# Routing of the third mixture in one block over all 24 token tiles

## The chip, the cores and the metric

The kernel runs on one core of a Trainium2 chip. The metric is the device time of one execution in microseconds, the median of three runs; lower is better. Nothing is shared with other cores.

## What is computed

The program is a whole audio tower: a patch projection, an LSTM, three attention or state-space layers and four feed-forward layers, three of which are mixtures of experts. The change is in the last mixture (the "third mixture", tile names `route_*`, `dispatch_*`, `experts_*` and `gather_*` in the profile near the end). Of the reference it is this:

```python
# x is (64, 45, 128): 2880 tokens; E = 8 experts, TOP_K = 1
router_logits = xf @ Wr + br
topk_logits, topk_idx = jax.lax.top_k(router_logits, 1)
topk_gates = jax.nn.softmax(topk_logits, axis=1)      # one value: always 1
for e in range(E):
    h = jax.nn.relu(xf @ W1[e] + b1[e])
    oe = h @ W2[e] + b2[e]
    out = out + jnp.where((idx == e)[:, None], gate * oe, 0.0)
```

The kernel does not run each expert on each token. It chooses an expert for each token, gives the token a row ("slot") in a buffer in DRAM sorted by expert, in blocks of 128 rows that each belong to one expert, scatters the tokens there, runs the experts block by block, and gathers the results back.

## The kernel before

Tokens stand as columns: `k.n` is 128 x 2880. They are cut into NLC = 6 chunks of LC = 480 columns and NTT = 24 tiles of TT = 120 tokens (QT = 4 tiles to a chunk). The third mixture is `relu_moe`, which runs four blocks one after another: `choose_experts`, `dispatch`, `block_experts`, `gather`. Each block begins and ends with a barrier of all engines (`Core.block`, L79 and L80): no engine starts the next one before the last engine has left the one before. GpSimd also counts up each of the block's semaphores before it. All waits are written out by hand with semaphores, and each engine runs its own list in order.

`choose_experts` (L2229): GpSimd makes constants; then TensorE, ScalarE and VectorE go through the six chunks in a loop. TensorE makes logits of a chunk (L2281, 8 x 480), ScalarE adds the bias on the way out of PSUM (L2314), TensorE turns the four tiles (L2287), VectorE takes them from PSUM (L2335), finds the best expert of each tile (L2338, L2341) and writes a one-hot row of 8 per token (`s.both`, L2357). There is one buffer of each kind, and the loop of TensorE waits for the chunk's own logits before it turns them. After the loop 24 matmuls with a matrix of ones sum the tokens of each expert (L2291). From the counts VectorE and TensorE make the first row of each expert (L2364 to L2373) and the owner of each block (L2377 to L2384, `s.table`, read by the next stage but one).

`dispatch` (L2387): again a loop over six chunks. ScalarE copies a chunk of `k.n` (L2461), TensorE turns its four tiles (L2429) and counts, for each tile q of the chunk, the tokens of the same expert before each token: a matmul with a triangle (`s.lower`, L2434), one with ones for each earlier tile of the chunk (L2436), and one that adds `s.first` (L2438); then the chunk's own totals (L2440). VectorE takes the turned tokens (L2477), picks the count (L2481), moves `s.first` on (L2483) and writes the slots (L2485, L2487). GpSimd scatters the chunk's four tiles, one indirect DMA of 120 rows each (L2412), and at the end waits for all 24 to land. TensorE waits for `first_moved` of the chunk before.

`block_experts` (L2501) begins with the loads of rows and weights (L2561, L2536), and does 16 groups of two blocks; its first layer is L2598. `gather` (L2719) fetches the rows by `s.slot`. Neither is changed.

The second mixture (`swiglu_moe`, L2868) does its routing without loops and with two buffers; its rows serve below as nearest ones. It has 64 experts and six choices to a token.

Of the kernel before, what the change touches and what calls it, by code (L numbers as in the profile page):

```python
# [8 lines left out]
I32 = mybir.dt.int32  # L9
# [2219 lines left out]
def choose_experts(nc, k, name, Wr, br, s):  # L2229
# [4 lines left out]
    E, TOP, soft = s.E, s.TOP, br is None  # L2234
    spans = -(-s.blocks // TT)
    with Core(nc, name) as c:
        wr, bias = c.sb("wr", [P, E]), c.sb("bias", [E, 1])
        iota_i = c.sb("iota_i", [TT, E], I32)
        fill_i, fill = c.sb("fill_i", [TT, MOST_BLOCKS], I32), c.sb("fill", [TT, MOST_BLOCKS])
        number_i, number = c.sb("number_i", [TT, spans], I32), c.sb("number", [TT, spans])  # L2240
        yield [(wr[:], Wr)] + ([] if soft else [(bias[:], br.rearrange("(e o) -> e o", o=1))])
        lt = c.sb("lt", [E, LC])
        prob = c.sb("prob", [TT, QT, E])
        peak, total, total_r = (c.sb(n, [TT, QT]) for n in ("peak", "total", "total_r"))
        best, besti = c.sb("best", [TT, QT, 8]), c.sb("besti", [TT, QT, 8], U32)
        bestf = c.sb("bestf", [TT, QT, TOP])
        oh = c.sb("oh", [TT, QT, TOP, E])
# [4 lines left out]
        lt_ps, lg_ps = c.ps("lt_ps", [E, BANK]), c.ps("lg_ps", [TT, QT, E])  # L2252
        row_ps, tot_ps = c.ps("row_ps", [TT, BANK]), c.ps("tot_ps", [TT, BANK])
        passed = c.sem("passed")
        const_ready, lt_done, lt_ready, turned, chunk_read, exp_in, exp_out, chosen, counted = (
            c.sem(n) for n in ("const_ready", "lt_done", "lt_ready", "turned", "chunk_read",
                               "exp_in", "exp_out", "chosen", "counted"))
        taken_ready, taken_turned, takenT_ready, first_done, owner_ready, owner_turned = (
            c.sem(n) for n in ("taken_ready", "taken_turned", "takenT_ready", "first_done", "owner_ready", "owner_turned"))
        block = c.block()  # L2260

        @block.gpsimd
# [12 lines left out]

        @block.tensor
        def _(pe):
            pe.wait_ge(const_ready, 2)
            with pe.Fori(0, NLC) as i:
                pe.wait_ge(lt_ready, i + 1)  # L2280
                pe.matmul(lt_ps[:, 0:LC], wr[:], k.n[:, ts(i, LC)], start=True, stop=True).then_inc(lt_done, 1)  # L2281
                pe.wait_ge(lt_ready, i + 2)

                pe.wait_ge(chunk_read, i + 1)
                pe.sem_inc(passed, 1)
                for q in range(QT):
                    mm = pe.transpose(lg_ps[:, q, :], lt[:, q * TT:(q + 1) * TT], k.ident[0:E, 0:E])  # L2287
                mm.then_inc(turned, 1)
            pe.wait_ge(chosen, 2)
            for j in range(NTT):  # L2290
                mm = pe.matmul(tot_ps[:, 0:E], k.ones[0:TT, 0:TT], s.both[:, j, :], start=(j == 0), stop=(j == NTT - 1))  # L2291
            mm.then_inc(counted, 1)

            pe.wait_ge(taken_ready, 2)
            pe.transpose(lt_ps[:, 0:TT], taken[:], k.ident[0:TT, 0:TT]).then_inc(taken_turned, 1)
            pe.wait_ge(takenT_ready, 2)
            pe.matmul(tot_ps[:, 0:E], takenT[:], s.lower[0:E, 0:E], start=True, stop=True).then_inc(first_done, 1)
            pe.wait_ge(owner_ready, 2)
            for w in range(spans):
                mm = pe.matmul(row_ps[0:1, w * TT:(w + 1) * TT], owner[:, w:w + 1], k.ident[0:TT, 0:TT], start=True, stop=True)  # L2300
# [3 lines left out]
        def _(act):  # L2304
            act.activation(peak[:, 0:1], k.eps[0:TT, 0:1], ACT.Exp)
            with act.Fori(0, NLC) as i:
                act.wait_ge(turned, i + 1)
                act.wait_ge(lt_done, i + 2)
                if soft:
                    act.copy(lt[:], lt_ps[:, 0:LC]).then_inc(lt_ready, 1)  # L2310
                    act.wait_ge(exp_in, i + 2)
                    act.activation(prob[:], prob[:], ACT.Exp).then_inc(exp_out, 1)
                else:
                    act.activation(lt[:], lt_ps[:, 0:LC], ACT.Identity, bias=bias[:, 0:1]).then_inc(lt_ready, 1)  # L2314

        @block.vector
        def _(dve):
            dve.wait_ge(const_ready, 2)
            wide = lambda x: x.unsqueeze(2).to_broadcast([TT, QT, E])
            with dve.Fori(0, NLC) as i:  # L2320
                dve.wait_ge(turned, i + 2)
                if soft:
                    dve.tensor_reduce(peak[:], lg_ps[:], AX_X, ALU.max)
                    dve.drain()
                    dve.tensor_tensor(prob[:], lg_ps[:], wide(peak[:]), ALU.subtract)
                    dve.drain().then_inc(chunk_read, 1)
                    dve.drain().then_inc(exp_in, 1)
                    dve.wait_ge(exp_out, i + 2)
                    dve.tensor_reduce(total[:], prob[:], AX_X, ALU.add)
                    dve.drain()  # L2330
                    dve.reciprocal(total_r[:], total[:])
                    dve.drain()
                    dve.tensor_tensor(prob[:], prob[:], wide(total_r[:]), ALU.mult)
                else:
                    dve.tensor_copy(prob[:], lg_ps[:]).then_inc(chunk_read, 1)  # L2335
                dve.drain()
                for q in range(QT):
                    dve.max(best[:, q, :], prob[:, q, :])  # L2338
                dve.drain()
                for q in range(QT):  # L2340
                    dve.max_index(besti[:, q, :], best[:, q, :], prob[:, q, :])  # L2341
                if soft:
                    dve.tensor_reduce(total[:], best[:, :, 0:TOP], AX_X, ALU.add)
                    dve.drain()
                    dve.reciprocal(total_r[:], total[:])
                dve.drain()
                dve.tensor_copy(bestf[:], besti[:, :, 0:TOP])
                dve.drain()
                dve.tensor_copy(s.expert[:, ts(i, QT), :], bestf[:])
                if soft:  # L2350
                    dve.tensor_tensor(s.gate[:, ts(i, QT), :], best[:, :, 0:TOP],
                                      total_r[:].unsqueeze(2).to_broadcast([TT, QT, TOP]), ALU.mult)
                for q in range(QT):
                    dve.tensor_tensor(oh[:, q, :, :], s.iota[:].unsqueeze(1).to_broadcast([TT, TOP, E]),
                                      bestf[:, q, :].unsqueeze(2).to_broadcast([TT, TOP, E]), ALU.is_equal)
                dve.drain()
                dve.tensor_reduce(s.both[:, ts(i, QT), :], oh[:].rearrange("p q t e -> p q e t"), AX_X, ALU.add)  # L2357
                dve.drain()
            dve.drain().then_inc(chosen, 1)
            dve.wait_ge(counted, 2)  # L2360
            dve.tensor_copy(count[:], tot_ps[:, 0:E])
            dve.drain()

# [6 lines left out]
            dve.tensor_copy(takenT[:], lt_ps[:, 0:TT]).then_inc(takenT_ready, 1)  # L2370
            dve.wait_ge(first_done, 2)
            dve.tensor_tensor(end[:], taken[:], tot_ps[:, 0:E], ALU.add)
            dve.tensor_scalar(s.first[:], tot_ps[:, 0:E], float(P), None, ALU.mult)  # L2373
            dve.drain()

# [8 lines left out]
            dve.tensor_copy(s.table[:], row_ps[0:1, 0:s.blocks])  # L2384


def dispatch(nc, k, name, s, slots_in, shared=None):  # L2387

    E, TOP = s.E, s.TOP
    SH = shared.shape[0] if shared is not None else 0  # L2390
    with Core(nc, name) as c:
        oh = c.sb("oh", [TT, QT, TOP, E])
        slot = c.sb("slot", [TT, QT, TOP])
        xc = c.sb("xc", [P, LC])
        w = c.sb("w", [P, max(SH, 1), 3 * P])
        act_g, hid = ([c.sb(f"{n}{e}", [P, LC]) for e in range(2)] for n in ("act_g", "hid"))
        g_ps, u_ps = ([c.ps(f"{n}{e}", [P, BANK]) for e in range(2)] for n in ("g_ps", "u_ps"))
        y_ps = c.ps("y_ps", [P, BANK])
# [1068 lines left out]
```

## Time and profile before

| | us |
|---|---|
| median of three runs | 2268.26 (2264.14 to 2271.6) |
| the profiled execution, its own time | 2271.12 |
| span of the profiled execution | 2269.6 |
| choice of the third mixture, first instruction to last | 2030.75 to 2068.75 |
| places and scatter (`dispatch`) | 2070.34 to 2129.55 |
| first load of the experts | 2135.03 |
| experts, up to the first gather | 2135.03 to about 2231 |

Over the whole span TensorE is busy 74%, VectorE 40%, ScalarE 32%, GpSimd 26%. These are means over some thirty stages that follow each other through barriers, so what the third mixture's routing is worth can only be read from its own stretch of the trace: which engine works there, who waits for whom, and what its last event is.

### The profile page before, as it was taken

Reading aid. Unit: us, or ns where it says so; the run is one execution under the profiler, and the core shown is the slowest. Engines: PE = TensorE matmul, PEld = TensorE weight load, DVE = VectorE, ACT = ScalarE, POOL = GpSimd, SP = SyncE. Lnnn points to the kernel's source line nnn. Section 1 sums busy time; section 2 is a strip of 40 time slices with the busy share of each in tenths; the row PEclk is TensorE's granted clock in tenths of the full one; section 3 lists DMA queues with packets and bytes.
Section 4 is the critical chain, followed back from the end, with each engine's and each line's share of the span. In section 5 each row is a group of like instructions: output and inputs, shape, how many; then the busy total and the mean of one; then the engine's idle time right before and its main releaser. Section 6 shows DMA issues by size and latency. Waiting matters only on the chain. (4 is left out here: it accounts for less than half of the span.)

```text
span 2269.6 us, 36516 instructions
## 1 busy us (share of the span) xinstructions
PE 1670.2 (74%) x11025; PEld 1179.1 (52%) x11025; DVE 919.2 (40%) x2442; ACT 717.1 (32%) x1792; POOL 595.1 (26%) x717
## 2 busy tenths in 40 slices
PE   3699997185798638997349457877887668977693
PEld 2355554032365338997226344776873224646682
DVE  1156663656254431221857564322551312642000
ACT  0345553023554303443021201222223234640151
POOL 0000000001010171222810077732734710211324
PEclk8789997596855758999559658998998878555596
DMA  1390000240000217775100013999992100000382
GB/s 39 98 276 1 2 1 10 81 134 1 5 2 1 63 29 202 228 227 149 43 11 1 8 43 91 345 322 287 342 323 66 45 11 1 2 1 9 107 263 73
DMA packets 252807, 223.73 MB, mean 99 GB/s; under 512 B 26179, under 2 KB 230693, under 8 KB 252568
## 3 DMA queue, kind: packets, MB, share of 16 engines
q1 hardware_dynamic: 184242, 149.49, 22.1%
q0 software_dynamic: 19712, 40.01, 5.6%
q10 hardware_dynamic: 48704, 32.38, 4.6%
q8 instruction: 77, 1.26, 0.2%
q14 instruction: 72, 0.59, 0.1%
HBM read 165.26 MB, written 57.44 MB: 98 GB/s over the span
## 5 line engine op out<-in xcount | busy, mean ns | idle before, releaser
L3112 PE MATMUL moe2x_bank<-moe2x_xT,moe2x_w 128*128 128x128 f32 x1056 | 140.2, 289 | 45.3 <-issue 42.9
L2978 POOL DMA_INDIRECT slots_in<-moe2x_xtok,moe2x_slot x144 | 150.1, 1042 | 84.0 <-issue 84.0
L3112 PEld LDWEIGHTS moe2x_bank<-moe2x_xT,moe2x_w 128*128 128x128 f32 x1056 | 129.5, 200 | 54.5 <-issue 40.2
L1820 PE MATMUL expert_y_ps<-expert_w,expert_hid 128*90 128x128 f32 x1024 | 123.5, 274 | 0.0
L1852 ACT ACTIVATE expert_hid<-expert_hid_ps,moe_b1T 128x180 f32<-128x180 f32 x256 | 84.2, 411 | 121.7 <-PE expert_hid_ps L1808 121.7
L1820 PEld LDWEIGHTS expert_y_ps<-expert_w,expert_hid 128*90 128x90 f32 x1024 | 114.4, 160 | 0.1
L3335 DVE COPY moe2x_xT<-moe2x_bank 128x512 f32<-128x512 f32 x66 | 45.6, 691 | 159.9 <-PE moe2x_bank L3100 159.7
L567 POOL TENSOR_TENSOR h<-h,lstm_h1T 128x64 f32<-128x64 f32 x45 | 20.9, 465 | 338.3 <-DVE lstm_h1T L543 338.3
L282 ACT ACT_TABLE_LOAD x12 | 15.4, 1283 | 287.6 <-PEq L80 287.6
L2988 POOL DMA_INDIRECT moe_got<-slots_out,moe_slot_back x72 | 77.6, 1078 | 91.0 <-DMA slots_out<-moe2x_y 69.3
L2836 POOL DMA_INDIRECT moe_got<-slots_out,moe_slot_back x72 | 77.5, 1077 | 83.2 <-SPq L60 61.6
L1808 PE MATMUL expert_hid_ps<-expert_xT,expert_w 128*128 128x180 f32 x512 | 91.4, 323 | 2.2 <-DMA expert_w<-in_L_ffn_w 1.8
L3192 ACT ACTIVATE moe2x_act_g<-moe2x_bank 128x512 f32<-128x512 f32 x66 | 39.4, 597 | 158.8 <-PE moe2x_bank L3112 154.8
L1900 POOL DMA_DIRECT2D slots_out<-expert_y x64 | 43.8, 684 | 174.5 <-DVE expert_y L1875 174.5
L3122 PE MATMUL moe2x_bank<-moe2x_w,moe2x_hid 128*128 128x128 f32 x528 | 73.2, 283 | 13.8 <-DVE moe2x_hid L3342 13.5
L1808 PEld LDWEIGHTS expert_hid_ps<-expert_xT,expert_w 128*128 128x128 f32 x512 | 80.1, 195 | 2.7 <-issue 2.0
L1057 PE MATMUL sink_y<-sink_gated,sink_ew 128*128 128x480 f32 x96 | 40.8, 585 | 52.6 <-DVE sink_gated L1120 52.4
L3122 PEld LDWEIGHTS moe2x_bank<-moe2x_w,moe2x_hid 128*128 128x128 f32 x528 | 66.6, 198 | 16.2 <-DVE moe2x_hid L3342 15.9
L239 PE MATMUL ln_xc<-h,centre 128*128 128x480 f32 x84 | 51.7, 739 | 23.0 <-PEq L80 23.0
L387 PE MATMUL lstm_zA<-lstm_u,lstm_h0T 128*64 128x384 f32 x352 | 67.8, 507 | 0.0
L1875 DVE TENSOR_TENSOR expert_y<-expert_y_ps,moe_b_wide 90x256 f32<-90x256 f32 x64 | 26.9, 421 | 99.9 <-PE expert_y_ps L1820 99.9
L262 DVE TENSOR_TENSOR n<-ln_xc,ln_inv 128x480 f32<-128x480 f32 x42 | 27.6, 658 | 92.0 <-ACT ln_inv L305 92.0
(568 smaller groups left out, 3851.7 us busy)
## 6 DMA issues: line engine op xcount, KB each, us to landing
moe2x_w<-in_L_ffn_W SPq DMA_DIRECT2D x198, 192.0 KB
expert_w<-in_L_ffn_w SPq DMA_DIRECT2D x128, 256.0 KB
slots_in<-zeros SPq DMA_DIRECT2D x1, 16896.0 KB, 61.8
moe2x_rows<-slots_in SPq DMA_DIRECT2D x66, 256.0 KB, 5.4
slots_out<-moe2x_y ACTq DMA_DIRECT2D x66, 256.0 KB, 5.2
moe2x_w<-in_L_ffn_W ACTq DMA_DIRECT2D x66, 192.0 KB, 5.2
sink_gates<-gate_rows SPq DMA_DIRECT2D x6, 1920.0 KB, 8.2
experts_w<-in_L_ffn_W SPq DMA_DIRECT2D x16, 514.0 KB
```

Source lines behind the costliest of these rows:

```text
L239: pe.matmul(xc[:, i, 0:LC], k.centre[:], src[:, ts(lo + i, LC)], start=True, stop=True).then_inc(centred, 1)
L387: mm = pe.matmul(zA[halves[e], 0:3 * P].rearrange("b (g u) -> b g u", g=3), h0T[:, q, :], u0[:, q, 0:3, e, :], start=False, stop=(q == H0 ...
L1808: mm = pe.matmul(hid_ps[p][f // 2][:, (f % 2) * CAP:(f % 2 + 1) * CAP], w1[g][:, f * P:(f + 1) * P], xT[p][:], start=True, stop=True)
L1820: mm = pe.matmul(out, hid[p][:, f, s * HC:(s + 1) * HC], w2[g][:, f, :], start=(f == 0), stop=(f == HID - 1))
L1852: act.activation(hid[p][:, f, :], hid_ps[p][f // 2][:, (f % 2) * CAP:(f % 2 + 1) * CAP], ACT.Gelu_apprx_tanh, bias=b1T[:, f, ts(e, 1)])
L1900: pool.dma_start(slots_out[ts(e, CAP), :].rearrange("(s p) d -> p s d", p=HC), y[p][:]).then_inc(y_out[p], 16)
L2836: pool.indirect_dma_start(out=self.got[at % self.GOT][:, t, :], out_offset=None, in_=self.source, in_offset=bass.IndirectOffsetOnAxis(ap=s ...
L2978: pool.indirect_dma_start(out=slots_in, out_offset=bass.IndirectOffsetOnAxis(ap=slot[:, j, t:t + 1], axis=0), in_=xtok[:, j, :], in_offset ...
L2988: pool.indirect_dma_start(out=got[j % GOT][:, t, :], out_offset=None, in_=slots_out[h], in_offset=bass.IndirectOffsetOnAxis(ap=slot_back[: ...
L3112: mm = pe.matmul(up_ps[p][f][:, b * P:(b + 1) * P], w[r][:, b, f * P:(f + 1) * P], xT[p][:, b * P:(b + 1) * P], start=True, stop=True)
L3122: mm = pe.matmul(y_ps[p][:, b * P:(b + 1) * P], hid[p][:, b * P:(b + 1) * P], w[r][:, b, 2 * P:3 * P], start=True, stop=True)
L3335: dve.tensor_copy(xT[n % 2][:], x_ps[:, 0:G * P]).then_inc(xT_ready, 1)
```

## The change

`choose_experts` and `dispatch` become one block, `place_single`, without loops (all steps are written out). `relu_moe` calls it in place of the two. Per-chunk work that stays: logits (now in two buffers, the next chunk's issued before the present one is turned), bias, turning of the logits. The turned logits of all 24 tiles stand in one PSUM bank; ScalarE copies them once. VectorE then works on all 24 tiles at a time: 24 searches for the largest and 24 for its index, one comparison for the one-hot rows (120 x 192), and a running sum over the tiles in five doubling steps (`run`). TensorE needs one matmul for the totals and three for the places of all tiles. All slots are ready at once; only then does GpSimd start its 24 scatters, which run with no wait but for the turned tokens (`x_ready`), four of whose six chunks are turned after the places. ScalarE takes the turned tokens from PSUM. The owners of the blocks come last. The semaphores counted up ahead of blocks are 18 where there were 16 and 11. `dispatch`'s part for shared experts, and the softmax part of `choose_experts`, are dropped; the third mixture used neither.

```diff
+            pool.wait_ge(slots_ready, 2)
+            for j in range(NTT):
+                if j % QT == 0:
+                    pool.wait_ge(x_ready, j // QT + 2)
+                pool.indirect_dma_start(out=slots_in, out_offset=bass.IndirectOffsetOnAxis(ap=s.slot[:, j, 0:1], axis=0),
+                                        in_=s.xtok[:, j, :], in_offset=None, bounds_check=s.blocks * P - 1,
+                                        oob_is_err=False).then_inc(stored, 16)
+            pool.wait_ge(stored, 16 * NTT)
...
-            with pe.Fori(0, NLC) as i:
-                pe.wait_ge(lt_ready, i + 1)
-                pe.matmul(lt_ps[:, 0:LC], wr[:], k.n[:, ts(i, LC)], start=True, stop=True).then_inc(lt_done, 1)
+            logits(0)
+            for i in range(NLC):
+                if i + 1 < NLC:
+                    logits(i + 1)
                 pe.wait_ge(lt_ready, i + 2)
...
+                    mm = pe.transpose(lg_ps[:, QT * i + q, :], lt[i % 2][:, q * TT:(q + 1) * TT], k.ident[0:E, 0:E])
+            mm.then_inc(lg_done, 1)
+            for i in range(2):
+                turn(i)
+            pe.wait_ge(counted, 2)
+            pe.matmul(small_ps[:, 0:E], k.ones[0:TT, 0:TT], summed[:, NTT - 1, :], start=True, stop=True).then_inc(totalled, 1)
             pe.wait_ge(taken_ready, 2)
+            pe.transpose(small_ps[0:E, 0:TT], taken[:], k.ident[0:TT, 0:TT]).then_inc(taken_turned, 1)
+            cols = cum_ps[:, 0:NTT * E]
+            pe.matmul(cols, s.lower[:], s.both[:].rearrange("p j e -> p (j e)"), start=True, stop=False, skip_group_check=True)
+            pe.matmul(cum_ps[:, E:NTT * E], k.ones[0:TT, 0:TT], summed[:, 0:NTT - 1, :].rearrange("p j e -> p (j e)"), start=False,
+                      stop=False, skip_group_check=True)
             pe.wait_ge(takenT_ready, 2)
+            pe.matmul(small_ps[:, 0:E], takenT[:], s.lower[0:E, 0:E], start=True, stop=True).then_inc(first_done, 1)
+            pe.wait_ge(first_ready, 2)
+            pe.matmul(cols.rearrange("p (j e) -> p j e", e=E), k.ident[0:TT, 0:TT],
+                      s.first[:].unsqueeze(1).to_broadcast([TT, NTT, E]), start=False, stop=True, skip_group_check=True).then_inc(cum_done, 1)
+            for i in range(2, NLC):
+                turn(i)
             pe.wait_ge(owner_ready, 2)
...
+            act.wait_ge(lg_done, 2)
+            act.copy(lg[:], lg_ps[:]).then_inc(lg_ready, 1)
+            for i in range(NLC):
+                act.wait_ge(x_turned, i + 2)
+                act.copy(s.xtok[:, ts(i, QT), :], x_ps[i % 2][:]).then_inc(x_ready, 1)
...
+            for j in range(NTT):
+                dve.max(best[:, j, :], lg[:, j, :])
+            dve.drain()
+            for j in range(NTT):
+                dve.max_index(besti[:, j, :], best[:, j, :], lg[:, j, :])
...
+            dve.tensor_tensor(s.both[:], s.iota[:].unsqueeze(1).to_broadcast([TT, NTT, E]),
+                              bestf[:].unsqueeze(2).to_broadcast([TT, NTT, E]), ALU.is_equal)
+            dve.drain()
+            dve.tensor_copy(run[0][:], s.both[:])
+            dve.drain()
+            for n, step in enumerate(STEPS):
+                old, new = run[n % 2], run[(n + 1) % 2]
+                dve.tensor_copy(new[:, 0:step, :], old[:, 0:step, :])
+                dve.tensor_tensor(new[:, step:NTT, :], old[:, step:NTT, :], old[:, 0:NTT - step, :], ALU.add)
+                dve.drain()
...
+            dve.tensor_tensor(at[:], cum_ps[:, 0:NTT * E].rearrange("p (j e) -> p j e", e=E), s.both[:], ALU.mult)
+            dve.drain()
+            dve.tensor_reduce(slot_f[:], at[:], AX_X, ALU.add)
+            dve.drain()
+            dve.tensor_copy(s.slot[:, :, 0], slot_f[:])
+            dve.drain().then_inc(slots_ready, 1)
...
-        yield from choose_experts(nc, k, "route3", Wr, br, s)
-        dispatch(nc, k, "dispatch3", s, slots_in)
+        yield from place_single(nc, k, "place3", Wr, br, s, slots_in)
```

## Rows read from the trace of the kernel before

**Rows 1.** Windows: stretch, its length, busy us of each engine, clock, DMA.

```profile
core 0: us, PE busy (x) PEld busy (x) DVE busy (x) ACT busy (x) POOL busy (x), PEclk, DMA share, GB/s
2030.70:2068.80 38.10, 25.05 (x89) 13.75 (x89) 14.30 (x130) 4.11 (x7) 1.17 (x8) 0.50 0.00 0
2070.30:2129.60 59.30, 48.73 (x240) 48.18 (x240) 10.17 (x54) 3.55 (x6) 23.96 (x24) 0.50 0.09 24
2129.60:2135.03 5.43, 0.00 (x0) 0.00 (x0) 0.00 (x0) 0.00 (x0) 0.00 (x0) 0.50 0.04 11
2135.03:2231.00 95.97, 85.65 (x611) 76.20 (x612) 6.80 (x16) 40.89 (x145) 16.82 (x32) 0.91 0.67 220
```

**Rows 2.** Waits from 2030 to 2135: us in total, times, longest.

```profile
POOL slots_in L2412 <- DVEq L2488: 68.1, 6, 49.2
DVE dispatch_oh L2481 <- PE dispatch_tot_ps L2440: 37.3, 6, 6.2
```

**Rows 3.** Timeline (start, duration, engine, line): first chunk of the choice, logits.

```profile
2032.44 1.76 PE L2281 MATMUL route_lt_ps<-n,route_wr 128*8 x2 [5.82 <-POOLq L2274]
2034.24 0.65 ACT L2314 ACTIVATE route_lt<-route_lt_ps,route_bias 8x480 f32<-8x480 f32 x1 [3.27 <-PE route_lt_ps L2281]
...
2035.04 0.53 PE L2287 MATMUL route_lg_ps<-ident,route_lt 8*120 8x8 f32 x4 [0.83 <-ACT route_lt L2314]
```

**Rows 4.** Timeline: the searches of the first chunk on VectorE.

```profile
2035.90 0.37 DVE L2338 MAX8 route_best<-route_prob 120x8 f32<-120x8 f32 x4
...
2036.43 0.16 DVE L2341 FIND_INDEX8 route_besti<-route_best,route_prob 120x8 uint32<-120x8 f32 x1
...
2036.56 0.16 DVE L2341 FIND_INDEX8 route_besti<-route_best,route_prob 120x8 uint32<-120x8 f32 x1
```

**Rows 5.** Timeline: from the loop's end to the experts' first rows.

```profile
2054.65 9.77 PE L2291 MATMUL route_tot_ps<-moe_both,ones 120*120 120x8 f32 x48 [2.93 <-DVEq L2359]
...
2064.70 0.35 DVE L2364 TENSOR_TENSOR route_over<-route_count,route_fill 120x184 f32<-120x184 f32 x1
...
2065.55 0.37 PE L2295 MATMUL route_lt_ps<-ident,route_taken 120*8 120x120 f32 x1 [1.13 <-DVEq L2368]
2065.95 0.27 DVE L2370 COPY route_takenT<-route_lt_ps 8x120 f32<-8x120 f32 x1 [0.49 <-PE route_lt_ps L2295]
...
2066.28 0.56 PE L2297 MATMUL route_tot_ps<-moe_lower,route_takenT 8*120 8x8 f32 x2 [0.36 <-DVE route_takenT L2370]
```

**Rows 6.** Timeline: first and last scatter of 24, and the next block's start.

```profile
2080.13 0.17 DVE L2487 CAST moe_slot<-dispatch_slot 120x4 f32 x1 [0.15 <-issue]
...
2081.24 1.07 POOL L2412 DMA_INDIRECT slots_in<-moe_xtok,moe_slot  x1 [49.19 <-DVEq L2488]
...
2128.56 0.99 POOL L2412 DMA_INDIRECT slots_in<-moe_xtok,moe_slot  x1 [0.30 <-issue]
2135.03 0.39 SPq L2561 DMA_DIRECT2D experts_rows<-slots_in  x1
```

**Rows 7.** Timeline: the second mixture's routing, first logits, later ones, wide operations.

```profile
1265.07 1.86 PE L3020 MATMUL moe2x_bank<-n,moe2x_wr 128*64 128x480 f32 x2 [8.79 <-POOLq L2971]
...
1271.39 1.02 PE L3020 MATMUL moe2x_bank<-n,moe2x_wr 128*64 128x480 f32 x2
1271.52 0.38 ACT L3162 COPY moe2x_lg<-moe2x_bank 120x256 f32<-120x256 f32 x1
...
1274.07 0.43 DVE L3240 TENSOR_TENSOR moe2x_both<-moe2x_half_oh 120x256 f32<-120x256 f32 x1
```

**Rows 8.** The second mixture's scatters (line L2978): durations min/median/max, and landing.

```profile
L2978 POOL DMA_INDIRECT slots_in<-moe2x_xtok,moe2x_slot x144: 992/994/2394, 1305.4 to 1498.0; - x144
...
DMA to landing us min/median/max: 2.3/2.4/3.8
```

**Rows 9.** Timeline: the experts' first layer, one group early and one later.

```profile
2146.69 3.57 PE L2598 MATMUL experts_up_ps<-experts_xT,experts_w 128*128 128x128 f32 x15 [0.52 <-DVE experts_xT L2692]
...
2163.86 1.95 PE L2598 MATMUL experts_up_ps<-experts_xT,experts_w 128*128 128x128 f32 x16
```

More of the change, by code:

```diff
@@ L2226, in __init__, with place_single @@
         self.table = c.sb("table", [1, self.blocks], I32)
-def choose_experts(nc, k, name, Wr, br, s):
-    E, TOP, soft = s.E, s.TOP, br is None
+def place_single(nc, k, name, Wr, br, s, slots_in):
+    E = s.E
     spans = -(-s.blocks // TT)
+    STEPS = [1 << n for n in range(NTT.bit_length()) if 1 << n < NTT]
     with Core(nc, name) as c:
         wr, bias = c.sb("wr", [P, E]), c.sb("bias", [E, 1])
[L2238 to L2247, printed above, removed]
+        iota_i, fill_i, number_i = c.sb("iota_i", [TT, E], I32), c.sb("fill_i", [TT, MOST_BLOCKS], I32), c.sb("number_i", [TT, spans], I32)
+        fill, number = c.sb("fill", [TT, MOST_BLOCKS]), c.sb("number", [TT, spans])
+        yield [(wr[:], Wr), (bias[:], br.rearrange("(e o) -> e o", o=1))]
+        lt = [c.sb(f"lt{p}", [E, LC]) for p in range(2)]
+        lg = c.sb("lg", [TT, NTT, E])
+        best, besti = c.sb("best", [TT, NTT, 8]), c.sb("besti", [TT, NTT, 8], U32)
+        bestf = c.sb("bestf", [TT, NTT])
+        run = [c.sb(f"run{p}", [TT, NTT, E]) for p in range(2)]
         count = c.sb("count", [TT, E])
@@ L2251, in choose_experts @@
         passed_end, owner = c.sb("passed_end", [TT, spans, E]), c.sb("owner", [TT, spans])
[L2252 to L2259, printed above, removed]
+        at, slot_f = c.sb("at", [TT, NTT, E]), c.sb("slot_f", [TT, NTT])
+        lt_ps, lg_ps = [c.ps(f"lt_ps{p}", [E, BANK]) for p in range(2)], c.ps("lg_ps", [TT, NTT, E])
+        x_ps = [c.ps(f"x_ps{p}", [TT, QT, P]) for p in range(2)]
+        cum_ps, small_ps = c.ps("cum_ps", [TT, BANK]), c.ps("small_ps", [TT, BANK])
+        stored = c.pool_dma_sem("stored")
+        const_ready, lt_done, lt_ready, lg_done, lg_ready, x_turned, x_ready, counted, totalled = (
+            c.sem(n) for n in ("const_ready", "lt_done", "lt_ready", "lg_done", "lg_ready", "x_turned", "x_ready", "counted", "totalled"))
+        taken_ready, taken_turned, takenT_ready, first_done, first_ready, cum_done, slots_ready, owner_ready, owner_turned = (
+            c.sem(n) for n in ("taken_ready", "taken_turned", "takenT_ready", "first_done", "first_ready", "cum_done", "slots_ready",
+                               "owner_ready", "owner_turned"))
         block = c.block()
+        summed = run[len(STEPS) % 2]
         @block.gpsimd
@@ L2278, in _, with logits, turn @@
             pe.wait_ge(const_ready, 2)
-            with pe.Fori(0, NLC) as i:
-                pe.wait_ge(lt_ready, i + 1)
-                pe.matmul(lt_ps[:, 0:LC], wr[:], k.n[:, ts(i, LC)], start=True, stop=True).then_inc(lt_done, 1)
+            def logits(i):
+                if i >= 2:
+                    pe.wait_ge(lt_ready, i)
+                pe.matmul(lt_ps[i % 2][:, 0:LC], wr[:], k.n[:, ts(i, LC)], start=True, stop=True).then_inc(lt_done, 1)
+            def turn(i):
+                if i >= 2:
+                    pe.wait_ge(x_ready, i)
+                for q in range(QT):
+                    mm = pe.transpose(x_ps[i % 2][:, q, :], k.n[:, i * LC + q * TT:i * LC + (q + 1) * TT], k.ident[:])
+                mm.then_inc(x_turned, 1)
@@ L2304, in _ @@
         def _(act):
-            act.activation(peak[:, 0:1], k.eps[0:TT, 0:1], ACT.Exp)
-            with act.Fori(0, NLC) as i:
-                act.wait_ge(turned, i + 1)
+            for i in range(NLC):
                 act.wait_ge(lt_done, i + 2)
[L2309 to L2314, printed above, removed]
+                act.activation(lt[i % 2][:], lt_ps[i % 2][:, 0:LC], ACT.Identity, bias=bias[:, 0:1]).then_inc(lt_ready, 1)
+            act.wait_ge(lg_done, 2)
+            act.copy(lg[:], lg_ps[:]).then_inc(lg_ready, 1)
+            for i in range(NLC):
+                act.wait_ge(x_turned, i + 2)
+                act.copy(s.xtok[:, ts(i, QT), :], x_ps[i % 2][:]).then_inc(x_ready, 1)
         @block.vector
@@ L2318, in _ @@
             dve.wait_ge(const_ready, 2)
[L2319 to L2335, printed above, removed]
-                dve.drain()
[L2337 to L2358, printed above, removed]
@@ L2359, in _ @@
-            dve.drain().then_inc(chosen, 1)
-            dve.wait_ge(counted, 2)
-            dve.tensor_copy(count[:], tot_ps[:, 0:E])
+            dve.wait_ge(lg_ready, 2)
+            for j in range(NTT):
[4 more added lines that the diff above has]
+            dve.drain()
+            dve.tensor_copy(bestf[:], besti[:, :, 0])
+            dve.drain()
@@ L2362, in _ @@
+            dve.drain().then_inc(counted, 1)
+            dve.wait_ge(totalled, 2)
+            dve.tensor_copy(count[:], small_ps[:, 0:E])
             dve.drain()
@@ L2501, in block_experts @@
+            dve.tensor_copy(s.table[:], small_ps[0:1, 0:s.blocks])
 def block_experts(nc, k, name, s, W, B2, slots_in, slots_out):
```

124 lines of the change are left out of this document (6 added, 118 removed).

## Prediction

> **What bounds the kernel now.** I read the windows first, to find the third mixture's routing and what works in it. From 2030.75 to 2135.03, 104.3 us, nothing of the experts runs, and the next stage (96 us) is a separate block [rows 1]. So every microsecond by which the experts' first load comes earlier is a microsecond of the whole time, if the experts then take as long as before. The reader is to see in [rows 1] that TensorE is the busy engine of both halves (25 of 38 us and 49 of 59) at half clock, 1.2 GHz, while VectorE does 24 us in all. The waits come second: GpSimd waited 68 us for slots and VectorE 37 us for TensorE's counts [rows 2]. The scatters themselves need only 24 x 1.0 us and are late in each chunk because the counting matmuls (L2434 to L2440: 36 passes per chunk) come before them. Third, the timeline gives the prices of single steps.
>
> The stretch splits like this: the choice's loop from the first logits at 2032.44 to the totals at 2054.65, 22.2 us; totals 9.8 us; first rows and owners to 2068.75, 4.3 us [rows 3, 5]; a barrier of 1.6 us; six rounds of dispatch, 2070.34 to 2129.55, 59.2 us; and 5.5 us from the last scatter's end to the first load of the experts, for landing, the barrier and the semaphores [rows 1, 6].
>
> **The change part by part.** All times run from 2032.44, when TensorE has its constants; that beginning is unchanged.
>
> (a) Logits of six chunks. Cold, one chunk is two records in 1.76 us, of which some 0.16 overlaps the next: 1.6 us. The four small transposes are 0.5 us, the bias 0.65 us [rows 3]. With two buffers the bias hides under the next chunk's logits. TensorE's list is then 6 x 1.6 + 4 x 0.5 = 11.6, and for the last chunk a wait of 0.95 (bias and its two hand-overs), plus 0.5: 13.1 us with the clock low throughout. In the second mixture's routing, written in the same way, the same pair of records fell from 1.86 to 1.02 us, 6.3 us after the first one [rows 7]: there the clock had risen to 2.4 GHz. With the rise at the same distance here, half of the last three chunks goes: 10.1 us. Against the rise speaks that the old loop never left 0.50, nor did dispatch, where TensorE was busy 82% of the time [rows 1]. The new list has no gaps between its wide matmuls, as in [rows 7], so I take 10.1, and keep 13.1.
>
> (b) One copy of 120 x 192 by ScalarE: below the 0.38 of 256 columns [rows 7], 0.45 with its hand-over.
>
> (c) VectorE, all in a row. Four searches in 0.37 are 0.07 apart: 24 take 1.8 us. Index searches are 0.14 apart: 24 take 3.35 [rows 4]. Cast, one-hot and drains: 0.7, by 0.35 for 184 and 0.43 for 256 columns [rows 5, 7]. The copy to `run` 0.35. Five doubling steps: each a short copy (0.12), an add of 184 down to 64 columns (0.35 to 0.23) and a drain (0.08), 2.5 us in all. With hand-overs 9.0 us. If each drain cost 0.15 instead of 0.08, as before the cast in the old loop [rows 6], there would be some 1.5 to 2 us more; if copies of this width ran faster than adds, 1 us less.
>
> (d) Totals to slots. One matmul pair (0.56) in place of 24 pairs (9.77) [rows 5]; count, comparison and sum as before, 1.1; with hand-overs 1.8. Then the transposed block counts (0.40). Here TensorE's order adds a wait: two matmuls of 192 and 184 columns stand before the one that makes the first rows. 480 columns take 1.6 us, so they take 0.65 each, 1.3 together, and the copy of `takenT` (0.27) hides beneath them; then 0.56 for the first rows, 2.35 with hand-overs. First rows and ends on VectorE 0.35, the third wide matmul 0.75, then multiply, reduce and cast 1.1. Sum 6.35 us. Of these 1.0 is the price of that order.
>
> (e) From the cast to the first scatter GpSimd took 1.11 - 0.17 = 0.94 us [rows 6].
>
> Sum (a) to (e): 10.1 + 0.45 + 9.0 + 6.35 + 0.94 = 26.8 us, so the first scatter is at 2059.3 (before 2081.24, but then only four tiles were ready).
>
> (f) The scatters. Before, five of the six groups hid beneath the counting of the next. Now nothing hides them: they are the whole of the second half. 0.99 plus 0.30 between two [rows 6], 24 make 31.1 us. In the second mixture 144 ran in one go at a median of 0.994 us, landing within 3.8 us [rows 8], so no backlog is to be expected. The first took 1.07: if all did, 24 x 1.37 = 33 us. This is the part of the gain that is given back: the scatters leave 31 us bare, where in the old form the last group alone was bare.
>
> (g) Moved behind the places: four chunks of turned tokens (some 1.1 us of TensorE and 0.6 of ScalarE each) and the owners and the table. On TensorE the owners' matmul is queued behind the four `turn`s, so the table comes some 7 us after the slots; its readers wait for the barrier anyway, 24 us later. The ninth tile's scatter needs chunk 2 only 10 us after the first. All of this costs nothing as long as the scatters take 31 us; without that cover it would cost about 5 us.
>
> (h) One barrier less is inside the sum (1.6 us). Two more semaphores ahead of the block: two stretches of 16 and of 11 semaphores took 2.1 and 1.6 us, 0.1 each, so 0.2 us later. The end, 5.5 us, stays.
>
> The new first load of the experts: 2059.3 + 31.1 + 5.5 + 0.2 = 2096.1, against 2135.03: **39 us less**. The profiled execution took 2271.12 (span 2269.6 and 1.5 around it), so it would become 2232. It lies 2.9 above the median of the three runs; from the median 2268.26 the same difference gives 2229.3.
>
> What is late next is the chain of scatters, 31 of the 65 us that remain.
>
> A rule against the change: TensorE now stands idle for some 35 us before the experts, some 14 before the change. The trace shows that the clock was at 0.50 in that gap already, and that the experts' own matmuls raised it: 15 took 3.57 us at 2146.69, 16 took 1.95 at 2163.86 [rows 1, 9]. The Trainium skill, "TensorE: Matmul & The Clock Gate" (Part 1: The HAM clock gate), says that the low clock is the default, that activity releases it, and that how many matmuls run cold differs between runs of one kernel. By that rule the experts start cold in both kernels and the sum keeps its 39 us; the trace agrees as far as the two rows go.
>
> **The rivals.**
> 1. The logits stay at 1.2 GHz. For: the old loop did so in the same stage, and its weights are only 8 columns wide. Against: [rows 7]. 3.0 us more: 2232.3.
> 2. The scatters are slower in one go, or VectorE's drains are (+1.9, +2): up to 2233.2, with rival 1 up to 2236. For: the first scatter's 1.07, and that GpSimd's scatters never ran here while ScalarE wrote `xtok`. Against: [rows 8], where they did.
> 3. The gain is not what it seems because the scatters are the true floor. If VectorE's chain were twice as long as I say (9 us more), the gain would be 30 us: 2238. Its prices are all rows of the same operations, so I give it little.
> 4. Slower than before: the longer idle keeps the experts from ever reaching 2.4 GHz. A group of two blocks has the first layer's 16 passes in 1.95 us warm and about 3.8 cold; PE is busy almost throughout, a group is about 5 us warm, so 4.6 us more per cold group. Sixteen groups would cost about 70 us: 2229 + 70 = 2299. It decides from the ninth cold group on (39 / 4.6 = 8.5). Against it: the clock was already low through dispatch and the gap, and rose within the experts.
> 5. It doesn't do what it says: that the scatters don't run back to back because `x_ready` comes late. The chunks need 1.7 us each against 5.2 us of scatters; the margin is three times.
>
> **How the numbers follow.** My forecast 0.60, rival 1 0.22, rival 2 0.09, rival 3 0.05, rival 4 0.02, rival 5 and anything unseen 0.02 (half of it within 0.3% of the time before). 0.3%, 6.8 us, is about what a measurement of this kernel can tell from no change. The first four cases are all faster by far more: 0.96 and half of the rest, 0.97. The range: 2229.3 less the 4.1 us by which the fastest run lay under the median, 2 us for cheaper VectorE steps and a sooner rise of the clock, and 3 us for experts whose first groups warm earlier: 2220. Upward 3.0 + 1.9 + 2 and 3.3 us for a slow run: 2239.5, and rival 3 partly in: 2241.
>
> **What would show it.** Logits: the last of the pairs near 1.0 us and PEclk 1.00 before the searches; if they stay at 1.76, rival 1. First scatter 27 us after the first logits. Scatters 1.30 us apart, 24 without a wait, and the wait of GpSimd for slots single and about 28 us. The experts' first load 65 us after the block's first instruction. An experts stage of 96 us; if it is longer, the load order or the clock was touched, and rival 4 begins. What would make me wrong is a stall between the written-out VectorE steps that no row shows, or a scatter that takes longer than the 0.99 us of both places where it was seen.

## The result, and the profile after

The changed kernel takes 2231.25 us (median of four runs, 2223.53 to 2234.98) against 2266.26 us for the one before (four runs, 2264.14 to 2271.6, the fourth run beside the changed kernel): ratio 0.984, 95% interval 0.981 to 0.987. Five later runs of the changed kernel gave 2224.25 against 2261.44 (nine runs), ratio 0.982 (0.980 to 0.984). The medians thus differ by 35.0 and 37.2 us. The profiled execution of the changed kernel has a span of 2230.6 us, 39.0 less than before.

The windows of the changed kernel, cut at the block's start, the first scatter, the end of the last scatter, the experts' first load and just ahead of the first gather (columns as in [rows 1]):

```profile
2029.60:2059.50 29.90, 18.41 (x66) 8.71 (x67) 10.69 (x97) 6.16 (x11) 1.17 (x8) 0.61 0.00 1
2059.50:2090.50 31.00, 1.77 (x9) 1.00 (x8) 0.18 (x1) 1.49 (x3) 23.97 (x24) 0.56 0.16 46
2090.50:2095.97 5.47, 0.00 (x0) 0.00 (x0) 0.00 (x0) 0.00 (x0) 0.00 (x0) 0.50 0.05 13
2095.97:2192.10 96.13, 85.85 (x612) 76.40 (x613) 6.79 (x16) 40.89 (x145) 16.82 (x32) 0.91 0.66 220
```

The reader is to see a stage in three pieces, 29.9 + 31.0 + 5.5 = 66.3 us, where [rows 1] had 104.3. TensorE is no longer busy beside the scatters: 1.8 of 31 us. The last line answers to the last of [rows 1]. Both windows end a little ahead of the first gather, which starts at 2192.25 and before at 2231.28: the experts take 96.28 us against 96.25, with TensorE's busy time and clock nearly the same (85.85 us and 0.91, before 85.65 and 0.91). From the first load to the end of the span it is 134.63 us, before 134.57. So in this pair of profiles 38.0 of the 39.0 us come from the stage and nothing was given back behind it; the last 1.1 us stood already at the block's start (2029.64, before 2030.75), in front of all that the change touches.

A second profile of the changed kernel (from the later runs) has a stage of 63.4 us and not 66.3. The 2.9 us are the logits: 9.2 us against 12.1, because TensorE's clock rose sooner. Behind the first load it takes 135.9 us and not 134.6. Both profiles stand in the table below, and a difference of such a size between two kernels there has to be set beside the logits column first.

The steps to the slots in the changed kernel, from its timeline:

```profile
2031.05 3.37 PE L2294 MATMUL place_lt_ps<-n,place_wr 128*8 128x480 f32 x4 [5.69 <-POOLq L2277]
...
2037.04 1.77 PE L2294 MATMUL place_lt_ps<-n,place_wr 128*8 128x480 f32 x2
...
2041.05 0.97 PE L2294 MATMUL place_lt_ps<-n,place_wr 128*8 128x480 f32 x2
...
2042.77 0.40 PE L2309 MATMUL place_lg_ps<-ident,place_lt 8*120 8x8 f32 x4 [0.41 <-ACT place_lt L2337]
...
2043.63 1.73 DVE L2349 MAX8 place_best<-place_lg 120x8 f32<-120x8 f32 x24 [16.25 <-ACT place_lg L2339]
...
2049.56 0.26 DVE L2359 COPY place_run<-moe_both 120x192 f32<-120x192 f32 x1
...
2052.32 0.57 PE L2314 MATMUL place_small_ps<-place_run,ones 120*120 120x8 f32 x2 [8.14 <-DVEq L2366]
...
2054.02 0.36 PE L2316 MATMUL place_small_ps<-ident,place_taken 120*8 120x120 f32 x1 [1.13 <-DVEq L2374]
2054.18 0.85 PE L2318 MATMUL place_cum_ps<-moe_both,moe_lower 120*120 120x192 f32 x2
2054.42 0.27 DVE L2376 COPY place_takenT<-place_small_ps 8x120 f32<-8x120 f32 x1 [0.48 <-PE place_small_ps L2316]
2054.82 0.82 PE L2319 MATMUL place_cum_ps<-place_run,ones 120*120 120x184 f32 x2
2055.57 0.57 PE L2322 MATMUL place_small_ps<-moe_lower,place_takenT 8*120 8x8 f32 x2
...
2058.39 0.18 DVE L2386 CAST moe_slot<-place_slot_f 120x24 int32<-120x24 f32 x1
...
2059.51 1.07 POOL L2282 DMA_INDIRECT slots_in<-moe_xtok,moe_slot  x1 [28.57 <-ACT moe_xtok L2342]
```

One matmul pair at 2052.32 stands where [rows 5] had 48 records in 9.77 us. The copy of `takenT` ends at 2054.69 and the matmul that reads it starts at 2055.57: between them TensorE does the two wide ones. The wait named last, on ScalarE's `xtok`, is an inference of the profile: that copy had long been done; GpSimd waited for the slots, whose cast ends at 2058.57.

The scatters of the changed kernel, by line, and its GpSimd waits (us in total, times, longest), beside [rows 2] and [rows 6]:

```profile
L2282 POOL DMA_INDIRECT slots_in<-moe_xtok,moe_slot x24: 992/993/1072, 2059.5 to 2089.5; - x24
```

```profile
POOL slots_in L2282 <- ACT moe_xtok L2342: 28.6, 1, 28.6
```

24 scatters at 0.993 us, 30.0 us from the first start to the last, 1.30 apart; six waits of 68.1 us in all became one of 28.6.

### The profile page after: what moved, and what is told of

Read it like the earlier page. It is cut to its first block and busy times, and to the rows that moved or that the text cites. A ratio compares the mean times of both kernels' runs of the same rounds, so it can differ in the third digit from the quotient of the medians.

```text
span 2230.6 us, 35638 instructions
## 1 busy us (share of the span) xinstructions
PE 1613.7 (72%) x10769; PEld 1124.8 (50%) x10769; DVE 905.5 (41%) x2356; ACT 717.1 (32%) x1792; POOL 595.1 (27%) x717
## 5 line engine op out<-in xcount | busy, mean ns | idle before, releaser
L2886 POOL DMA_INDIRECT moe_got<-slots_out,moe_slot_back x72 | 77.5, 1076 | 89.8 <-DMA slots_out<-moe2x_y 68.1
L3020 PE MATMUL moe2x_bank<-moe2x_w,moe2x_hid 128*128 128x128 f32 x528 | 73.0, 283 | 12.1 <-DVE moe2x_hid L3240 12.0
L1875 DVE TENSOR_TENSOR expert_y<-expert_y_ps,moe_b_wide 90x256 f32<-90x256 f32 x64 | 26.9, 421 | 99.8 <-PE expert_y_ps L1820 99.8
```

What stands on the lines that cost most here:

```text
L2886: pool.indirect_dma_start(out=got[j % GOT][:, t, :], out_offset=None, in_=slots_out[h], in_offset=bass.IndirectOffsetOnAxis(ap=slot_back[: ...
L3020: mm = pe.matmul(y_ps[p][:, b * P:(b + 1) * P], hid[p][:, b * P:(b + 1) * P], w[r][:, b, 2 * P:3 * P], start=True, stop=True)
```

## The experiments

"The stage" is the time from the block's first GpSimd instruction (its memset) to the experts' first row load. "Logits" runs from TensorE's first logits to the end of the last small transposes. "To scatter" runs from the block's start to the first scatter.

| kernel | stage us | logits us | to scatter us | block's start to end of span us |
|---|---|---|---|---|
| before | 104.3 | looped | 50.5 | 238.9 |
| changed | 66.3 | 12.1 | 29.9 | 201.0 |
| changed, second profile | 63.4 | 9.2 | 27.0 | 199.4 |
| old looped choice, new places | 70.0 | looped | 33.5 | 204.6 |
| new choice, old places | 91.1 | 9.2 | 37.3 | 225.6 |
| one buffer | 72.3 | 18.1 | 35.9 | 205.5 |
| half the scatters | 46.8 | 9.1 | 26.9 | 179.5 |
| sums first | 65.7 | 12.1 | 29.2 | 198.0 |
| + no wait for constants | 62.0 | 9.8 | 25.5 | 195.4 |
| + semaphores under cover | 61.1 | 9.8 | 25.5 | 194.7 |
| + early weights | 60.6 | 9.7 | 25.4 | 189.8 |
| + early weights, second profile | 60.6 | 9.7 | 25.4 | 189.6 |

Single executions differ by several us ahead of this stage (the changed kernel's block began at 2029.6 in one profile and 2027.5 in another), so the stage is compared, not the single total. Each of these rows is one execution.

**Old choice, new places.** The changed kernel with this put back (VectorE's and ScalarE's loops likewise, four tiles at a time):

```diff
-            logits(0)
-            for i in range(NLC):
-                if i + 1 < NLC:
-                    logits(i + 1)
+            with pe.Fori(0, NLC) as i:
+                pe.wait_ge(lt_ready, i + 1)
+                pe.matmul(lt_ps[0][:, 0:LC], wr[:], k.n[:, ts(i, LC)], start=True, stop=True).then_inc(lt_done, 1)
                 pe.wait_ge(lt_ready, i + 2)
...
-            for j in range(NTT):
-                dve.max(best[:, j, :], lg[:, j, :])
+            with dve.Fori(0, NLC) as i:
+                dve.wait_ge(lg_done, i + 2)
...
+                for q in range(QT):
+                    dve.max(best[:, q, :], lg[:, q, :])
```

> The changed kernel with the old looped choice of an expert put back (one buffer, four tiles at a time), places and scatter as changed. By 'the stage' I mean the time from the block's first GpSimd instruction to the experts' first row load: 104.3 us before, 66.3 us after. My theory (the gain comes from the counting of places, not from the choice): the loop ends 21.9 us after the first logits, the new form 18.4, so the stage is 69.8 us, 3.5 longer. Rival (the pipelined choice is what gained): the stage is 80 us or more.

The stage is 70.0 us, 3.7 longer; the rival's 80 is far off. Its first logits and the copy to `run`, from the timeline:

```profile
2027.75 1.76 PE L2306 MATMUL place_lt_ps<-n,place_wr 128*8 x2 [6.06 <-POOLq L2278]
...
2043.85 1.76 PE L2306 MATMUL place_lt_ps<-n,place_wr 128*8 x2
...
2049.63 0.26 DVE L2364 COPY place_run<-moe_both 120x192 f32<-120x192 f32 x1 [0.23 <-issue]
```

21.9 us to the one-hot rows, in the changed kernel 18.5 (2031.05 to 2049.56). Against the second profile of the changed kernel the old loop costs 6.6 us. So the pipelined choice gives between a tenth and a sixth of the gain (3.7 of 38.0, 6.6 of 40.9), by when the clock rises. In the loop, VectorE's searches of a chunk lay beneath TensorE's logits of the next; searched all at once they lie bare, and that takes back a large part of what the two buffers give (19.2 us of logits in the loop against 12.1 or 9.2).

**New choice, old places.** The old `dispatch` behind the new choice and totals:

```diff
+            dve.tensor_copy(s.expert[:, :, 0], bestf[:])
...
         yield from place_single(nc, k, "place3", Wr, br, s, slots_in)
+        dispatch(nc, k, "dispatch3", s, slots_in)
```

> The changed kernel with the old dispatch block put back behind the new choice and totals (places chunk by chunk in a loop, scatters beneath it). My theory: table ready 27.7 us after the block's start, a barrier of 1.6, dispatch 59.2 and 5.5 to the first row load: stage 94 us, 28 longer than the changed kernel and 10 shorter than before. Rival (the choice carries the gain): the stage is 75 us or less.

91.1 us. It is 24.8 us longer than the changed kernel where I had said 28, and 13.2 shorter than before where I had said 10. The 3 us are the clock: here it rose within the second chunk's logits (9.2 us for the six chunks against 12.1). Against the second profile of the changed kernel, whose logits also took 9.2, it is 27.7 longer. The waits of this kernel show the old picture of [rows 2] untouched:

```profile
POOL slots_in L2396 <- DVEq L2472: 54.8, 6, 36.0
DVE dispatch_oh L2465 <- PE dispatch_tot_ps L2424: 36.1, 6, 6.2
```

From its first scatter (2069.00) to its last (2116.32) are 47.3 us, as before (2081.24 to 2128.56) [rows 6]; in the changed kernel 30.0. So 17 us of the gain are the rounds of dispatch, and the rest of the 27.7 is what leads up to the first scatter (37.3 us against 27.0). Which of dispatch's own steps cost most (the narrow counting matmuls, the turning or the waits between engines) no run separates. The two partial kernels win 34.3 and 13.2 us, together 9.5 more than the 38.0 of both. Of this, 2.9 us are the clock again: against the changed kernel's second profile (40.9) it is 6.6. Those 6.6 us are in both partial kernels. They fit the totals: 24 pairs in 9.77 us gave way to one in 0.57, for which VectorE's running sum takes 2.76 us (2049.56 to 2052.32), 6.4 us less.

**One buffer.** A chunk's logits only after the chunk before is turned, so that one of the two buffers always stands idle:

```diff
-            logits(0)
             for i in range(NLC):
-                if i + 1 < NLC:
-                    logits(i + 1)
+                logits(i)
                 pe.wait_ge(lt_ready, i + 2)
```

> The changed kernel with one alteration: a chunk's logits are issued only after the chunk before has been turned. My theory: 2.95 us per chunk, 17.5 for six, against 12.1 measured, and the clock stays at 1.2 GHz in the gaps: the stage is 71.5 us, 5 longer; so the search over all tiles pays only together with the two buffers. Rival (ScalarE's bias is hidden anyway, or the clock rises all the same): 68 us or less.

72.3 us, 6.0 longer, all of it in the logits (18.1 against 12.1). Its last chunk still reads

```profile
2038.40 1.77 PE L2294 MATMUL place_lt_ps<-n,place_wr 128*8 128x480 f32 x2
2040.91 0.57 PE L2307 MATMUL place_lg_ps<-ident,place_lt 8*120 8x8 f32 x4 [0.74 <-ACT place_lt L2335]
```

and the window of all six shows a clock of 0.50. With one buffer the new choice is slower than the old loop by 2.3 us of stage (72.3 against 70.0): searching all tiles at once needs the two buffers even to break even. Both kernels had the clock at 0.50 through all of their logits, so this difference owes nothing to it.

**Half the scatters.** Every second scatter is left out, so half the tokens do not reach their slots.

```diff
             for j in range(NTT):
...
+                if j % 2 == 1:
+                    continue
                 pool.indirect_dma_start(...)
-            pool.wait_ge(stored, 16 * NTT)
+            pool.wait_ge(stored, 16 * NTT // 2)
```

> The changed kernel with every second scatter left out, so half of the tokens do not reach their slots; all else runs. My theory (24 scatters of 1.30 us stand bare on the path): the stage is 12 x 1.30 = 15.6 us shorter, 50.7 us, and the experts take as long as before. Rival (the end of the stage is set by the landing of a backlog, or by what TensorE and VectorE still do after the places): less than 8 us shorter. And if the fuller DMA traffic cost anything, the gap of 5.5 us to the first load would shrink.

The stage is 46.8 us, 19.5 shorter, more than the 15.6 expected. Start of the first scatter to start of the last is 14.4 us instead of 30.0: 15.6 exactly. 3.0 are the logits (9.1 against 12.1, the clock again), so against the second profile of the changed kernel the stage is 16.6 shorter. The last 1.0 lies in the end of the block:

```profile
2066.77 1.00 POOL L2284 DMA_INDIRECT slots_in<-moe_xtok,moe_slot  x1 [0.30 <-issue]
2072.28 0.39 SPq L2461 DMA_DIRECT2D experts_rows<-slots_in  x1
```

4.5 us from the end of the last scatter to the load, against 5.5 with 24 of them. What in those 5.5 us grows with the number of scatters stays open. The rival of a backlog or of other engines setting the end falls: nothing else was waiting behind the scatters.

**Sums first.** The two wide matmuls issued behind the totals:

```diff
             pe.matmul(small_ps[:, 0:E], k.ones[0:TT, 0:TT], summed[:, NTT - 1, :], start=True, stop=True).then_inc(totalled, 1)
-            pe.wait_ge(taken_ready, 2)
-            pe.transpose(small_ps[0:E, 0:TT], taken[:], k.ident[0:TT, 0:TT]).then_inc(taken_turned, 1)
             cols = cum_ps[:, 0:NTT * E]
             pe.matmul(cols, s.lower[:], s.both[:].rearrange("p j e -> p (j e)"), start=True, stop=False, skip_group_check=True)
...
+            pe.wait_ge(taken_ready, 2)
+            pe.transpose(small_ps[0:E, 0:TT], taken[:], k.ident[0:TT, 0:TT]).then_inc(taken_turned, 1)
             pe.wait_ge(takenT_ready, 2)
```

> The changed kernel with the two wide counting matmuls (192 and 184 columns) issued right after the totals, while VectorE makes the block counts, not behind the transposed counts. My theory: 1.0 us less on the path, the stage 65.3 us. Rival: the totals come out later or VectorE waits elsewhere, 66.3 us.

65.7 us, with the same 12.1 us of logits. The timeline of this kernel:

```profile
2046.09 0.57 PE L2314 MATMUL place_small_ps<-place_run,ones 120*120 120x8 f32 x2 [8.14 <-DVEq L2366]
2046.51 0.97 PE L2316 MATMUL place_cum_ps<-moe_both,moe_lower 120*120 120x192 f32 x2
...
2047.27 0.82 PE L2317 MATMUL place_cum_ps<-place_run,ones 120*120 120x184 f32 x2
...
2048.66 0.56 PE L2322 MATMUL place_small_ps<-moe_lower,place_takenT 8*120 8x8 f32 x2 [0.36 <-DVE place_takenT L2376]
...
2051.48 0.18 DVE L2386 CAST moe_slot<-place_slot_f 120x24 int32<-120x24 f32 x1
```

From the totals to the end of the slots' cast it takes 5.57 us against 6.25 (6.26 in the second profile): the order cost 0.7 us, not 1.0.

**No wait for constants.** TensorE's wait moved behind the logits, which read none of them:

```diff
-            pe.wait_ge(const_ready, 2)
-
             def logits(i):
...
+            pe.wait_ge(const_ready, 2)
             pe.wait_ge(counted, 2)
```

> As the one before, and TensorE waits for GpSimd's constants only before the totals, not before the logits, which use none. My theory: TensorE starts 1.4 us sooner after the block's start, the stage is 63.9 us. If the clock does not rise sooner with it, up to 0.7 us of that is lost in the last logits.

62.0 us: 3.7 less, of which 1.4 is the earlier start (logits at the block's start, not 1.4 us behind it) and 2.3 the logits (9.8 against 12.1), where the clock rose in the third chunk. That these 2.3 us come from this edit is not shown: kernels with the old start have logits of 9.1, 9.2 and 12.1 us, and the changed kernel itself took both 9.2 and 12.1. The three kernels with the earlier start had 9.7 or 9.8 in all four profiles.

**Semaphores under cover.** The 18 of the experts' block are counted up while GpSimd waits for slots:

```diff
             pool.drain().then_inc(const_ready, 1)
+            if ahead is not None:
+                for sem in ahead.sems.values():
+                    pool.sem_inc(sem, 1)
             pool.wait_ge(slots_ready, 2)
```

> As the one before, and the 18 semaphores of the experts' block are counted up by GpSimd while it waits for the slots, not between the two barriers. My theory: 0.1 us each, 1.8 us less between the last scatter and the first row load (5.5 before): the stage is 62.1 us. Rival (the 5.5 us are landing and barriers): 63.9 us.

61.1 us: 0.9 less, half of what I expected. The last scatter ends at 2082.94 and the load is at 2087.53, 4.6 us, where it was 5.5: 0.05 us for a semaphore, not 0.1, if all of it is theirs. With the early weights below the same stretch is 4.1 us, with half the scatters and the semaphores as before 4.5, so other things move it too.

**Early weights.** SyncE loads the weights of the experts' first four groups as soon as the table is written; the buffers and their semaphores now live around both blocks, and GpSimd, which had loaded half of these weights behind the barrier, no longer does:

```diff
+        @block.sync
+        def _(sp):
+            sp.wait_ge(table_ready, 2)
+            for r in range(RING):
+                for b in range(s.group):
+                    e = sp.value_load(s.table[0:1, bass.ds(r * s.group + b, 1)], min_val=0, max_val=s.E - 1)
+                    loaded = ahead.sems[f"experts3_w_in{r}"]
+                    sp.dma_start(early.w[r][:, b, :], early.W[ts(e, 1), :, :].rearrange("o d f -> d (o f)")).then_inc(loaded, 16)
+                    sp.dma_start(early.b2[r][:, b, :], early.B2[ts(e, 1), :]).then_inc(loaded, 16)
```

> As the one before, and the weights of the experts' first four groups are loaded by SyncE during the scatters, as soon as the table of owners is there. My theory: the stage stays at 62.1 us, since 4 MB of loads beside 24 small scatters leave their issue at 1.30 us; the experts' first layer starts about 3 us after the first row load, not 6.9, and the whole is 4 us shorter again. Rival (the experts are bound by later loads, or the scatters are slowed by the traffic): no gain or a loss.

GpSimd issued the scatters at the same pace beside 4 MB of loads (line of the scatters in this kernel); they landed later, at a median of 3.3 us (at most 4.8) against 2.4 with the semaphores under cover alone:

```profile
L2312 POOL DMA_INDIRECT slots_in<-moe_xtok,moe_slot x24: 993/994/1072, 2053.7 to 2083.7; - x24
```

and the experts' first layer came 3.5 us after the first row load, not 6.9 (2102.90 against 2095.97 in the changed kernel):

```profile
2088.82 3.56 SPq L2489 DMA_DIRECT2D experts_rows<-slots_in  x5
...
2092.30 1.01 PE L2528 MATMUL experts_up_ps<-experts_xT,moe_w 128*128 128x128 f32 x3 [0.52 <-DVE experts_xT L2622]
```

The stage is 60.6 us and from the first row load to the end of the span it is 129.2 us, against 133.6 in the kernel with the semaphores under cover: 4.4 us gained. That size is uncertain: the kernels without early weights and with all scatters took 132.3 to 135.9 us for this stretch. But both profiles with early weights had less than any of them (129.2 and 129.0), and the first layer's earlier start accounts for 3.4. The rival falls.

**Timed.** This kernel and the changed one, five runs each:

> The kernel with the sums first, no wait for constants, semaphores counted up under cover and the first weights loaded during the scatters, timed. From its profiled run, 189.8 us from the block's first GpSimd instruction to the end against 238.9 before and 201.0 in the changed kernel, my theory gives 49 us less than before: ratio 0.978, and 11 us less than the changed kernel. Rival (the parts before the block differ by as much from run to run): not distinguishable from the changed kernel.

> The changed kernel itself, timed on the same chip beside the one before it in this call: 38 us less than before by the profile, ratio 0.983. If the difference between this and the one before it is 0.4 to 0.6%, the further edits hold in the whole time as they do in the stage.

2212.80 us (2207.3 to 2219.71) and 2224.25 us (2221.3 to 2228.35), against 2261.44 before: ratios 0.977 (0.975 to 0.980) and 0.982 (0.980 to 0.984). The four edits together give 11.5 us, 0.5%, beyond the change, 49 us against the kernel before. In the profiles of these two, 9.8 of the 11.5 us lie behind the block's start (189.6 against 199.4). It is the fastest version run here that does the whole work.

## Why the prediction was right, point by point

I predicted 2229.3 us, 2220 to 2241, faster; it is 2231.25. The difference of the profiles, 39.0 us, is the 39 of my sum, but partly by luck: 1.1 us of it came from ahead of the block, and 1.0 of the stage's own was missing. The medians differ by 35.0 us, and the forecast started from a median of 2268.26 that a fourth run brought to 2266.26. The mechanism held; one term, the logits, was mis-sized.

- The place and the bound. The stage's microseconds are microseconds of the whole: the time after the first load was 134.6 us before and after. In single executions it is so only to a few us: the kernels whose experts are unchanged and get all tokens took 132.3 to 135.9.
- The start. "That beginning is unchanged" was 0.3 us off: from the block's first instruction to the first logits it takes 1.4 us, before 1.7.
- (a) Logits: 10.1 said, 12.1 measured, and this is the step that missed. The clock rose, but about 9.4 us behind the first logits. I had taken 6.3 from [rows 7], where the first fast pair of logits starts; four transposes ahead of it (0.70 us from 1270.30, where the same four had taken 1.11) show that the clock had risen there by about 5.4. So rival 1 (13.1) came two thirds true in this profile. Other executions of the same list took 9.1 to 9.8 us, the changed kernel's own second profile 9.2, so the value I took lies between what it does; what I had not put in is that it moves from run to run by 3 us.
- (b) 0.45, measured 0.46 (2043.17 to 2043.63).
- (c) VectorE's choice and running sum: 9.0 said, 8.7 measured (2043.63 to 2052.32). The doubt about slow drains was needless; the copy to `run` took 0.26 us against 0.36 for the comparison of the same width.
- (d) Totals to slots: 6.35 said, 6.25 measured. The price of TensorE's order was put at 1.0 and is 0.7 by the experiment that undoes it.
- (e) 0.94 and 0.94 (2058.57 to 2059.51).
- (f) The scatters: 31.1 said, 31.0 measured. That they stand bare was shown by halving them. The bound of 1.37 apart was not needed.
- (g) What was moved costs nothing, as said; the table was written 2.9 us behind the slots, not 7, because the four `turn`s took 3.7 us in all with the copies beneath them.
- (h) The end: 5.5 both. The price of a semaphore, taken from two stretches of different length, was twice too high in the experiment; in the sum it was 0.2 us.
- The rivals. Rival 2 is refuted by the rows of the scatters, rival 3 by (c) and (d), rival 5 by 24 scatters without a second wait. Rival 4, slower by cold experts: the experts took 96.28 us at 0.91 against 96.25 at 0.91, though TensorE had stood idle for 37 us. The statement of the Trainium skill, "TensorE: Matmul & The Clock Gate" (Part 1: The HAM clock gate), that activity releases the clock and that the number of cold matmuls differs between runs of one kernel agrees with this case in the second part: the same logits ran at 2.4 GHz from the second, third or fifth chunk on. The first part holds for the experts, which started at 1.2 GHz and rose as before, but not everywhere: in the attention stage ahead of this one the kernel before has TensorE busy all of 40 us at 0.50,

```profile
1950.00:1990.00 40.00, 40.00 (x543) 27.55 (x542) 27.33 (x69) 24.21 (x70) 10.46 (x27) 0.50 0.01 2
```

and there the measurement decides.

I had not weighed how little the pipelined choice would give by itself. The sum did not need it, but a reader could take from the change's name that both halves matter. By the runs the new choice with its two buffers is worth 3.7 us on top of the new places (6.6 when the clock rises early), the new places 27.7 us on top of the new choice and totals at the same length of logits, and the 6.6 us that stay in either partial kernel fit the new totals.

## What to carry to other kernels

Where a loop makes counts tile by tile with many narrow matmuls, a running sum over all tiles on VectorE and two or three wide matmuls do the same in a fraction (here 6.4 us less for the totals alone), and it can pay even if work that had been hidden (here 31 us of scatters) comes to lie bare: price the bare part before and after, as it becomes the next bound. Doing all tiles at once also takes VectorE's work out from beneath TensorE's, so it pays only if TensorE's own stretch gets shorter by more. And once a stage is bound by one queue, the idle ones are free for the next stage's set-up: its weights, its semaphores.

## What was not expected of the hardware

The moment at which TensorE's clock rises in the same list of instructions differs between executions: after about 2.6 us in the kernel with half the scatters and 9.4 us in the changed one, 3 us of time in a stage of 66. Where each chunk's logits were followed by a wait for ScalarE (the old loop and the one-buffer kernel) it never rose in 18 to 22 us. Here are an early and a late rise, first the kernel with half the scatters, then the changed kernel, windows over all six chunks (columns as in [rows 1]):

```profile
2026.90:2035.90 9.00, 8.58 (x36) 2.56 (x36) 0.00 (x0) 3.91 (x6) 0.00 (x0) 0.85 0.01 2
```

```profile
2031.00:2043.10 12.10, 11.64 (x37) 3.12 (x37) 0.00 (x0) 3.91 (x6) 0.00 (x0) 0.61 0.00 1
```

They are the same 36 matmul records (the 37th of the second window already belongs to the turning of the tokens), at a mean clock of 0.85 and 0.61. It is not the left-out scatters: in the second profile of the unaltered changed kernel the same 36 records take 9.1 us at 0.85.

```profile
2028.93:2038.04 9.11, 8.69 (x36) 2.59 (x36) 0.00 (x0) 3.91 (x6) 0.00 (x0) 0.85 0.01 2
```

A difference of 3 us between two profiles of such a stage is no effect of an edit until this has been taken out.
